# Routing of each batch moved into the attention round that follows it, in a two-layer attention and mixture-of-experts kernel

**Trace summary.** One profiled execution on the slowest core, in us unless ns is written; L12 is line 12 of the kernel. 1 busy time (PEld: TensorE's weight loads), 2 busy tenths in 40 slices (PEclk: granted clock), 3 DMA queues, 4 the chain that ended last, 5 costly groups with the idle time before them and its releaser, 6 DMA issues. The chain is left out here.

```text
span 2921.2 us, 55293 instructions
## 1 busy us (share of the span) xinstructions
PE 2345.9 (80%) x15044; PEld 1621.6 (56%) x15045; DVE 1623.7 (56%) x5716; ACT 1201.5 (41%) x2439; POOL 920.1 (31%) x980
## 2 busy tenths in 40 slices
PE   5899999966664999954899999999986653999970
PEld 2455555534443999942455544555544332999970
DVE  4666666644552666653566656556625542666647
ACT  2333333420002666650455545545640000666650
POOL 0000000007774666630101011100005775566650
PEclk7999999986776999975899999999996766999995
DMA  6344343354335666657656656564407335666659
GB/s 186 82 98 103 96 99 99 93 159 173 126 137 193 192 190 188 186 161 168 140 128 131 135 129 134 120 144 108 93 20 259 126 124 187 189 189 188 189 171 370
DMA packets 266451, 438.33 MB, mean 150 GB/s; under 512 B 33880, under 2 KB 168936, under 8 KB 266296
## 3 DMA queue, kind: packets, MB, share of 16 engines
q1 hardware_dynamic: 199968, 288.73, 36.8%
q0 software_dynamic: 62112, 143.71, 16.4%
q10 hardware_dynamic: 4224, 4.19, 0.4%
HBM read 246.45 MB, written 190.14 MB: 149 GB/s over the span
## 5 line engine op out<-in xcount | busy, mean ns | idle before, releaser
L1489 POOL DMA_INDIRECT ys<-ey,eplace x448 | 432.7, 966 | 312.6 <-issue 191.8
L1520 PEld LDWEIGHTS ebg<-exT,ewup 128*128 128x128 f32 x3584 | 471.3, 192 | 32.3 <-DVE ewup L1591 7.5
L745 ACT ACTIVATE pt_b<-s_b,sfac_b 128x512 f32<-128x512 f32 (+3 forms) x512 | 379.5, 791 | 266.5 <-PE s_b L567 265.2
L1520 PE MATMUL ebg<-exT,ewup 128*128 128x128 f32 x3584 | 476.4, 276 | 3.8 <-DVE ehT L1598 3.4
L857 DVE CUSTOM_DVE_ANT_0 r_b<-r_b,dwin_b 128x512 f32<-128x512 f32 x512 | 343.9, 716 | 243.1 <-PE r_b L544 227.0
L1105 POOL DMA_INDIRECT xs<-rxn,idx x384 | 372.1, 969 | 170.2 <-issue 113.4
L1591 DVE COPY ewup<-w_exp 128x512 f32 x448 | 191.8, 429 | 333.4 <-PE ebg L1520 225.8
L857 DVE CUSTOM_DVE_ANT_0 r_a<-r_a,cwin_a 128x128 f32<-128x128 f32 (+3 forms) x512 | 238.4, 518 | 153.2 <-PE r_a L544 130.3
L564 PE MATMUL s_b<-qst_b,kst_b 104*128 104x128 f32 (+3 forms) x1024 | 280.6, 368 | 9.4 <-DMA qst_b<-m 5.2
L1528 PE MATMUL eby<-w_exp,ehT 128*128 x896 | 267.5, 381 | 0.8 <-ACT ey L1565 0.8
L745 ACT ACTIVATE pt_a<-s_a 128x1024 f32<-128x1024 f32 (+3 forms) x256 | 169.6, 702 | 235.3 <-PE s_a L567 235.2
(11 more groups left out here) (211 smaller groups left out, 3462.8 us busy)
## 6 DMA issues: line engine op xcount, KB each, us to landing
ext<-xs SPq DMA_DIRECT2D x448, 160.0 KB
qst_b<-qk SPq DMA_DIRECT2D x128, 256.0 KB, 6.6
part<-ys SPq DMA_DIRECT2D x8, 3072.0 KB
x_res<-ys POOLq DMA_DIRECT2D x42, 512.0 KB, 6.8
qst_a<-qk SPq DMA_DIRECT2D x64, 256.0 KB, 4.7
kst_a<-qk SPq DMA_DIRECT2D x64, 256.0 KB, 5.2
w_exp<-in_gu SPq DMA_DIRECT2D x4, 4096.0 KB
qk<-hi_b SPq DMA_DIRECT2D x64, 256.0 KB
```

The lines of the kernel that those rows point to most:

```text
L745: nc.scalar.activation(pt[d % 2][pair][:, :, q0:q1], sbank[pair][:, :, q0:q1], ACT.Exp, scale=sfac[:, f, kb:kb + 1] if decayed else 1.0).t ...
L1489: nc.gpsimd.indirect_dma_start(ys_dram, bass.IndirectOffsetOnAxis(ap=at, axis=0), y[q % NB][:], None).then_inc(y_out[q % NB], 16)
L1520: mm = nc.tensor.matmul(bg[q % 2][:, half, :], wup[q % 2][:, (2 * c + half) * FI:(2 * c + half + 1) * FI], xT[q % 2][:, c, :], start=c == ...
```

**Old kernel.**

| | before |
|---|---|
| median of 3 runs | 2920.44 us (2920.38 to 2923.84) |
| the profiled execution, its time | 2922.86 us |
| its span | 2921.2 us |
| TensorE (PE) busy in the span | 2345.9 us (80%) |
| VectorE (DVE) busy | 1623.7 us (56%) |
| ScalarE (ACT) busy | 1201.5 us (41%) |
| GpSimd (POOL) busy | 920.1 us (31%) |
| mean granted TensorE clock | 0.881 |

**Reference program.**

```python
x = x + attn_a(layernorm(x))     # causal, ALiBi, softmax, output projection
x = x + ffn(layernorm(x))
x = x + attn_b(layernorm(x))     # low-rank keys and values, scores times decay, softmax
x = x + ffn(layernorm(x))        # same weights as the first ffn

def ffn(xf):
    scores = sigmoid(xf @ gate.T)
    sfc = scores + bias                                   # 32 experts in 8 groups
    gmask = groups whose max is among the 4 best
    topk_idx = 6 best experts of the groups kept
    tw = 2.5 * scores[topk_idx] / sum(scores[topk_idx])
    routed = sum over experts e of c[:, e] * (silu(xf @ g_e.T) * (xf @ u_e.T)) @ dn_e.T
    shared = (silu(xf @ sg.T) * (xf @ su.T)) @ sd.T
    return routed + shared
```

**Change tried.** The route phase is gone as a phase of its own. Its stages (names that begin with `r`) are placed into the attention round that follows the batch's own, the shared expert's too; only the last batch is routed after the last round. The 24 scatters of a batch are issued by GpSimd one round later still, six after each collecting transfer in attention b. The residual no longer stays in SBUF: it goes through DRAM, one batch at a time, in `xl` (for the layernorm of the batch to come) and `xa` (for the sum). There is one buffer of scattered rows (`xr`) in place of two. The expert weights are loaded into the memory of the attention's stacks once the last scores are computed. The final phase has four buffers in place of five. The diff, cut to its core:

```diff
+        plan = {
+            (0, 0): ([], [], early),
+            (0, 1): ([("oT", -1)], [], [("q", 0)]),
+            (0, 3): ([], [], [("q", 1)]),
+            (1, 0): ([("onT", 0)], [], [("k", 0), ("k", 1)]),
             (1, 1): ([], [("oT", 0)], []),
             (1, 2): ([("y", 0)], [], []),
-            (1, 3): ([], [], [("v", 0)]),
-            (2, 1): ([], [("oT", 1)], []),
-            (3, 1): ([], [("oT", 2)], []),
-            (3, 2): ([], [], [("ln", 2)] * more),
-            (3, 3): ([], [], [("scale", 2)] * more),
-        }.get((g, d // QUARTER), ([], [], []))
+            (1, 3): ([("rln", 0)], [], [("v", 0)]),
+            (2, 0): ([("rscale", 0)], [], []),
+            (2, 1): ([("rxT", 0)], [("oT", 1)], []),
+            (2, 2): ([("rlog", 0), ("rup", 0)], [], []),
+            (2, 3): ([("rchoose", 0), ("rup", 1)], [], []),
+            (3, 0): ([("rchoose", 1)], [], [("ln", 2)] * more),
+            (3, 1): ([("rchoose", 2)], [("oT", 2)], []),
+            (3, 2): ([("rplace", 0)], [], [("scale", 2)] * more),
+            (3, 3): ([("rrank", 0), ("rdown", 0)], [], []),
+        } if decayed else {
+            (0, 0): ([], [], early),
+            (0, 1): ([("oT", -1)], [], [("q", 0), ("q", 1)]),
+            (0, 2): ([], [], [("k", 0), ("k", 1)]),
+            (0, 3): ([("onT", 0)], [], []),
+            (1, 0): ([("y", 0)], [], []),
+            (1, 1): ([], [("oT", 0)], []),
+            (1, 2): ([("rln", 0)], [], []),
+            (1, 3): ([], [], [("v", 0)] + [("ln", 2)] * more),
...
+            (2, 0): ([("rscale", 0)], [], []),
+            (2, 1): ([("rxT", 0)], [("oT", 1)], [("scale", 2)] * more),
+            (2, 2): ([("rlog", 0), ("rup", 0)], [], []),
+            (2, 3): ([("rchoose", 0), ("rup", 1)], [], []),
+            (3, 0): ([("rchoose", 1)], [], []),
+            (3, 1): ([("rchoose", 2)], [("oT", 2)], []),
+            (3, 2): ([("rplace", 0)], [], []),
+            (3, 3): ([("rrank", 0), ("rdown", 0)], [], []),
+        }
+        before, now, after = plan.get((g, d // QUARTER), ([], [], []))
...
+    end = [("oT", -1), ("onT", 0), ("y", 0), ("rln", 0), ("rscale", 0), ("rxT", 0), ("rlog", 0), ("rup", 0), ("rchoose", 0),
+           ("rchoose", 1), ("rchoose", 2), ("rplace", 0), ("rrank", 0), ("rup", 1), ("rdown", 0)]
+    plan_end = [k for stage, r in end for k in banks_of(stage, r)] + [("tables", 0), ("tables", 1)]
...
+            def load_sum(m):
+
+                if owed is not None:
+                    sp.wait_ge(xl_out, 16 * (m + 1))
+                wait(sp, xa_out, 16 * m)
+                sp.dma_start(xa[:], x_rows(x_first, m)).then_inc(xa_in, 16)
+
+            def store_sum(m):
+
+                sp.wait_ge(radded, 2 * m + 2)
+                sp.dma_start(x_rows(x_final, m), xa[:]).then_inc(xa_out, 16)
...
+            load_sum(B - 1)
+            sp.wait_ge(s_mm, NP2 * B)
+            w_of = w_exp.rearrange("p (e n) -> p e n", e=E)
+            for c in range(DC):
+                sp.dma_start(w_of[:, :, c * 2 * FI:(c + 1) * 2 * FI],
+                             tab["gu"][:, c * P:(c + 1) * P, :].rearrange("e p n -> p e n")).then_inc(e_in, 16)
+            sp.dma_start(w_of[:, :, DC * 2 * FI:], tab["dn"].rearrange("e p n -> p e n")).then_inc(e_in, 16)
+            sp.wait_ge(zr_set, 1)
+            for i in range(1 + NSPARE):
+                sp.dma_start(zr(i)[:, D + E:XW], tab["pads"][:, i, :]).then_inc(zr_in, 16)
+            sp.wait_ge(zr_in, 16 * (1 + NSPARE))
+            for i in range(NSPARE):
+                sp.dma_start(xs_dram[E * CAP + i * P:E * CAP + (i + 1) * P, :], zr(1 + i)).then_inc(padded, 16)
+            sp.wait_ge(pad_ready, 1)
+            with sp.Fori(0, E // 8) as j:
+                for row in to_registers(nc, mybir.EngineType.SP, padu[0:1, bass.ds(j * 8, 8)], 0, E * CAP - P):
+                    sp.dma_start(xs_dram[bass.ds(row, P), :], zr(0)).then_inc(padded, 16)
+            store_sum(B - 1)
...
             def collect(q, k):
 
-                wait_alone(pool, owed_in, 16 * (TOPK * (q - 1) + k))
-                nc.gpsimd.dma_start(x_res[:, bass.ds(q * TB, TB), :],
-                                    chosen_rows[:, bass.ds(q * TB, TB), k, :],
-                                    accum_op=ALU.add).then_inc(owed_in, 16)
+                if k == 0:
+                    wait_alone(pool, xn_ready, q)
+                    wait_alone(pool, xl_out, 16 * q)
+                    nc.gpsimd.dma_start(xl[:], x_rows(x_prev, q)).then_inc(owed_in, 16)
+                else:
+                    wait_alone(pool, owed_in, 16 * ((TOPK + 1) * (q - 1) + k))
+                    nc.gpsimd.dma_start(xl[:], chosen_rows[:, bass.ds(q * TB, TB), k - 1, :],
+                                        accum_op=ALU.add).then_inc(owed_in, 16)
+
+            def route_roots(m):
+                pool.wait_ge(rvar_ready, m + 1)
+                nc.gpsimd.tensor_tensor(rrstd[:], rve[:], mhalf[:], ALU.pow).then_inc(rrstd_ready, 1)
+
+            def scatter(m, i, k0, k1):
+
+                if i == 0 and k0 == 0:
+                    wait_alone(pool, idx_ready, m + 1)
+                for k in range(k0, k1):
+                    nc.gpsimd.indirect_dma_start(xs_dram, bass.IndirectOffsetOnAxis(ap=idx[:, i, k:k + 1], axis=0),
+                                                 xr[:, i, :], None).then_inc(sent, 16)
 
             roots(0)
             if owed is not None:
-                for k in range(TOPK):
+                for k in range(TOPK + 1):
                     collect(1, k)
             for g in range(G - 1):
                 place_v(0, g)
 
-            def round_(n, more):
-                for g in range(G):
-                    if more and owed is not None and g < 3:
-                        collect(n + 2, 2 * g)
-                        collect(n + 2, 2 * g + 1)
-                    if g == 0:
-                        place_v(n, G - 1)
-                    else:
+            def round_(n, first, second, more, last):
+                place_v(n, G - 1)
+                for i in range(2 * TB):
+                    if more and owed is not None and i <= TOPK:
+                        collect(n + 2, i)
+                    if not first and not second and i < TB:
+                        scatter(n - 2, i, 0, TOPK)
+                if not first:
+                    route_roots(n - 1)
+                for g in range(1, G):
+                    if more and g == (G - 1 if decayed else 1):
+                        roots(n + 2)
+                    if not last:
                         place_v(n + 1, g - 1)
-                if more:
-                    roots(n + 2)
 
             roots(1)
-            round_(0, True)
-            with pool.Fori(1, B - 2) as n:
-                round_(n, True)
-            round_(B - 2, False)
-            place_v(B - 1, G - 1)
+            round_(0, *KINDS[0])
+            round_(1, *KINDS[1])
+            with pool.Fori(2, B - 2) as n:
+                round_(n, *KINDS[2])
+            round_(B - 2, *KINDS[3])
+            round_(B - 1, *KINDS[4])
+            for i in range(TB):
+                scatter(B - 2, i, 0, TOPK)
+            route_roots(B - 1)
+            for i in range(TB):
+                scatter(B - 1, i, 0, TOPK)
+            pool.wait_ge(sent, 16 * TB * TOPK * B)
...
                             pe.wait_ge(p1_max, NP1 * n + HG * TB * 2)
                             pe.wait_ge(on_ready, G * n - 1) if not first else pe.wait_ge(ml_ready, 1)
+                            if second:
+                                pe.wait_ge(r_in, 128)
+                                pe.wait_ge(before_cast, 1)
+                            elif not first:
+                                pe.wait_ge(radded, 2 * (n - 1))
...
+            def route_scale(m):
+
+                dve.wait_ge(rrstd_ready, m + 1)
+                wait(dve, sent, 16 * TB * TOPK * m)
                 for i in range(TB):
-                    st = nc.vector.bn_stats(stats[:, i, :], x(n, i))
-                st.then_inc(ln, 1)
-                wait_alone(dve, ln, 2 * n + 1)
-                for i in range(TB):
-                    st = nc.vector.bn_aggr(mv[:, i, :], stats[:, i, :])
-                st.then_inc(ln, 1)
-                dve.wait_ge(ln, 2 * n + 2)
-                nc.vector.tensor_scalar_add(ve[:], mv[:, :, 1], EPS).then_inc(var_ready, 1)
-
-            def scale(n, p, used):
-
-                dve.wait_ge(rstd_ready, n + 1)
-                wait(dve, sent[p], 16 * TB * TOPK * used)
-                for i in range(TB):
-                    st = nc.vector.tensor_scalar(xn[p][:, i, 0:D], x(n, i), mv[:, i, 0:1], rstd[:, i:i + 1],
+                    st = nc.vector.tensor_scalar(xr[:, i, 0:D], xa[:, i, :], rmv[:, i, 0:1], rrstd[:, i:i + 1],
                                                  ALU.subtract, ALU.mult)
-                st.then_inc(xn_ready, 1)
-
-            class tick:
-
-
-                def __init__(self, n):
```

(51 more changed lines are left out.)

**Predicted.** GpSimd's scatter queue was taken to pace the route stages, TensorE the attention rounds. From 2920.4 us, minus 549 for route stages, plus 238 for routing in rounds and 166 for tails, gave 2775 us, range 2715 to 2850.

**Effect.** Change in run time: +2.7%.

The changed kernel took 3004.18 us (median of 4 runs, 2985.91 to 3009.85) against 2921.18 us before (median of 4 runs, 2920.38 to 2923.84): ratio 1.0272, 95% interval 1.0225 to 1.0319. The profiled execution of the changed kernel is the slowest of its four; its span is 3008.2 us, 87.0 us above the 2921.2 of before.

What follows compares the result with a forecast made beforehand.

Steps and rivals of the forecast that it cites:

- What the route phase gives back: The two route stages, 549 us together, vanish as phases; 166 us stay as tails after the attentions.
- The tail: After each attention's last round: 24 scatters (34 us), last batch's chain (about 25), 24 scatters (34), less about 10: 83 us.
- The price of the work in the rounds: Routing work inserted into attention rounds, where TensorE is the limit: 17 us per round, 238 us over 14 rounds.
- at the rounds' higher clock and with some idle time to fill I take 17 us, over 14 rounds: Attention rounds: routing a batch costs TensorE 19 us at clock 0.70, taken as 17 us in the rounds, 238 us altogether.
- its strongest rival: In-order engines stall on one another at inserted stages, 12 us in each of 14 rounds: 2943 us; chance of slower 0.05.
- The chain of seven collects ahead of the layernorm root of the routed batch: Attention b: routing waits behind seven chained collects of 6.8 us with scatters between, part of the 12 us stalls per round.

**Why the prediction was wrong.**

The forecast was 2775 us (2715 to 2850), faster with a chance of 0.94; the kernel took 3004 us, 2.7% slower. The direction was wrong, and one term of the sum carries the miss of 229 us: the attention stretches grew by 481 us and not by the 238 that were added for them. The other terms came out within some 20 us.

**The main cause.** The rounds do not only pay for the routing work; the order of their transfers makes them wait. The largest part of that, and enough to turn a gain into a loss, is that in attention b one store and the collecting transfers ("collects", which add the expert results onto the residual) stand where they hold up the rounds. With the store of batch 1's residual moved from the end to the start of the first round, the kernel took 2955.7 us; with the collecting transfers of later batches also spread over the round (and their layernorm half a group later), 2888.8 us, which is 1.2% below the kernel before. These two placements cost 115 us (3004.2 - 2888.8), more than the 83 us by which the change lost, and half of the miss. Even so mended, the kernel is 114 us above the forecast.

**What the route phase gives back: right.** The forecast took 549 us for the two route stages and 166 us for what stays as tails, a gain of 383 us. From the last score to the first expert tile the two attentions went from 305.4 to 109.9 and from 310.3 to 102.2 us: 403.6 us gained. The tail was read correctly: in attention a two runs of 24 scatters took some 30 us each (34 forecast), with 30.7 us between them in which GpSimd waited for the last batch's places (25 forecast, without a row for it).

**The price of the work in the rounds: right in size.** The forecast took 17 us per round, 238 us. Rounds 6, which have no collects and lie outside the loop, gained 20.5 and 16.7 us of TensorE busy time (64.56 to 85.07, 93.87 to 110.53) and the last rounds 13.9 and 13.6; six such rounds and a last one in each attention make 6 x 20.5 + 13.9 + 6 x 16.7 + 13.6 = 251 us. In round 6 of attention a part of that is the clock (0.93, 1.00 before); in two runs that changed attention b alone (the early store, and collects of one partition) the same matmuls kept TensorE busy 80.4 and 80.5 us at 0.98, 16 us more than before. Without the shared expert the kernel took 2860.2 us, 144 us less, so the work is paid nearly in full. Little of the idle time that was to be filled was there.

**The step that failed: "at the rounds' higher clock and with some idle time to fill I take 17 us, over 14 rounds".** It priced the rounds as TensorE work at an unchanged clock and put new waits at nothing, also in round 0, which routes nothing. The attention stretches grew by 481 us: 184 are new idle time of TensorE and 297 busy time, of which 251 are the work above and some 46 the same matmuls at a lower clock (0.94 and 0.92 before, 0.87 and 0.85 after). The forecast had named the stalls as its strongest rival, with 12 us a round and 2943 us, but gave all that ends slower a chance of 0.05. Three things make up most of them:

1. The first round of attention b: 104.0 to 169.4 us. The residual has one buffer, so batch 2 can be collected only once batch 1 has been stored, and that store stood in SyncE's queue behind all loads and stores of queries, keys and maxima of the round. GpSimd waited 94.0 us for it, VectorE then 56.7 us for the chain of transfers, in program order before the maxima that TensorE needs. The store moved to the front of the round gave 109.5 us. Before, the residual was resident in SBUF and no such store existed. A buffer of its own for batch 1 changed little (3002.1 us): it is batch 2 that waits.
2. Rounds 1 to 5 of attention b: 510.7 to 693.1 us, of which the work, at 16.7 us a round, is 84. The collects, with six scatters behind each of the first four, crowd into the first half of the round, where the queries and keys are stored. What two runs show is that this costs time: with collects of one partition in place of 128 these rounds took 637.8 us, and with full ones spread over the round (after the early store, 693.9 us) 631.4. The way is read from the waits. A small transfer of the score maxima stands behind the stores; SyncE waited up to 16.1 us for it to land (4.0 before), the loads of queries and keys behind it came late, TensorE waited 49.5 us for them (nothing before), and its clock went from 0.96 to 0.89. With the collects spread, the waits for these loads fell from 42.8 to 10.4 us and the clock rose from 0.89 to 0.94.
3. The loop's jump back, in attention a. VectorE stands 4.7 to 4.9 us at each of three jumps, right after the last batch's ranks and sums, and TensorE waits 3.4 to 3.6 us for it. Before, no such time of VectorE is seen there and TensorE's longest wait for the maxima was 1.3 us. With rounds 2 to 5 written out the kernel took 2978.2 us, 26 us less, and these rounds of attention a 26.0 less. In attention b the jump is no new cost: TensorE waited 3.5 to 3.9 us at each of four jumps before and 2.8 to 2.9 at each of three after. The Trainium skill, "Runtime: NRT & Kernel Launch", section "Instruction fetch mechanics", says that a taken branch to a page outside the fetched window forces a fetch before execution goes on; the 4.9 us without a releaser agree with it, but nothing here shows the fetch itself, nor why attention a had no such time before.

**What was feared and did not come.** The chain of seven collects ahead of the layernorm root of the routed batch was the forecast's reason for stalls in attention b. VectorE waited for that root only 3.4 us over rounds 1 to 5 of attention b. The stalls came from the same transfers by another way, the DMA engines and SyncE's queue.

**What stays open.** Rounds 2 to 5 of attention a are still 97 to 102 us when written out, against 91.7 in round 1, and round 6, 92.2 us in the changed kernel, is then 99.1. SyncE waits there up to 12.6 us for the small transfer behind the stores (3.8 before), in rounds with scatters; but round 6 of the changed kernel has scatters too, waits 9.5 us for it, and loses little. A difference between them is the load of a later batch's residual, which stands right behind the small transfer; VectorE waits for it in each of rounds 2 to 5 and in neither round 1 nor 6:

```profile
DVE stats_a L1102 <- DMA xl_a<-in_x: 23.9, 4, 7.3
```

That the scatters or this load alone do it was not tried, nor were the early store, the spread collects and the written-out rounds together. The 9.0 us in the second experts phase, which now also loads 4 MB of residual, were not taken apart either.

**What to carry to other kernels.**

When a whole phase is folded into rounds that are already bound by one engine, price the work at that engine's full rate, and then price the schedule: for each queue, write down what stands ahead of every load that the bound engine waits for. If a resident buffer becomes a single one that is passed on, its release (here one store) has to stand as early in its queue as it is ready, in the first round above all. Bulk transfers that have a whole round of time should be spread over it, away from the burst of stores that a small, urgent transfer stands behind; here that was worth 67 us, though VectorE then waited 21 us for the last of them.

**What was not expected of the hardware.**

- A small transfer behind a burst of stores on one queue seems to wait for more than that queue: in attention a SyncE's longest wait for it was 12.6 us with scatters issued from GpSimd (rounds 2 to 5), 9.5 us in round 6, also with scatters, and 3.2 us in round 1, with the same stores and no scatters. The last four of the ten stores were issued within 5.1 us in round 1 and 7.8 us in round 5. No run took the scatters out alone. The Trainium skill, "DMA: Bandwidth & Descriptors", section "Queues, rings and completion order", says that each DMA engine takes turns between the queues that have work; that fits stores that slow down when another queue is busy.
- Waits of 5 to 10 us inside busy rounds went with a lower clock, so that they cost a second time: with the collects spread, the same 3655 matmuls of five rounds were busy 564.2 us at a granted clock of 0.94 in place of 600.5 us at 0.89. The idle time fell by 26.2 us and the busy time by 36.3.
- The idle time of VectorE at a loop's jump back is not a constant of the kernel. In attention a no such time is seen before the change and 4.7 to 4.9 us a jump after it; in attention b it was 3.7 to 4.1 us before and 3.0 to 3.1 us after. What sets it is not shown.
